# A decoder block: both branches ahead of the attention, the last block's first gate and up inside its last cycles, statistics spread over four cycles

**Trace summary.** The page is one execution under the profiler, slowest core; times in us unless marked ns, Lnnn a source line. Parts: engine busy times, 40 slices in busy tenths (PEclk is TensorE's granted clock), DMA queues, the critical chain, the costliest instruction groups (busy, mean ns, idle before and its releaser), DMA issues.

```text
span 734.8 us, 12334 instructions
## 1 busy us (share of the span) xinstructions
PE 711.3 (97%) x4082; PEld 554.5 (75%) x4082; DVE 523.6 (71%) x848; ACT 408.0 (56%) x747; POOL 95.5 (13%) x88
## 2 busy tenths in 40 slices
PE   9999999999999999999999999999999999999993
PEld 6788888888888888777667778876766647888882
DVE  6656578567776775766987786586699958677765
ACT  6342332324345666766776676666668754454542
POOL 2000000056001900000000000000022002303703
PEclk9999999999999999999999999999999999999997
DMA  8456542346665756576998875677697523433541
GB/s 280 172 193 223 163 167 71 116 156 205 204 223 192 247 186 205 179 230 233 297 322 289 257 257 177 200 230 228 221 302 267 188 95 115 164 129 130 178 151 60
DMA packets 70681, 145.10 MB, mean 197 GB/s; under 512 B 7920, under 2 KB 8192, under 8 KB 69984
## 3 DMA queue, kind: packets, MB, share of 16 engines
q1 hardware_dynamic: 69200, 137.26, 56.4%
q0 software_dynamic: 1200, 6.70, 2.4%
q10 hardware_dynamic: 224, 0.39, 0.2%
HBM read 142.23 MB, written 2.10 MB: 196 GB/s over the span
## 4 chain that ended last, share of the span: by engine, by line
PE 85%; DVE 6%; DMA 3%; issue 2%; ACT 2%; POOL 1%; SPq 0%; ACTq 0%; DVEq 0%; POOLq 0%
PE bank L561 39%; PE acc L561 17%; PE acc L870 7%; PE bank L772 7%; PE bank L737 6%; PE bank L848 6%; DMA wv<-wvh 1%; DMA a_raw<-a 1%; PE bank L750 1%; PE bank L594 1%; DMA b_raw<-b 1%; DVE score L1579 1%; DVE neg_max L1585 1%; DVE row_sum L1593 1%; PE bank L799 1%
## 5 line engine op out<-in xcount | busy, mean ns | idle before, releaser
L1320 DVE TENSOR_TENSOR a_lo<-a_raw,a_hi 128x1024 fp32r<-128x1024 f32 (+3 forms) x47 | 58.0, 1235 | 79.0 <-ACT a_hi L1032 71.5
L561 PE MATMUL bank<-feat_hi,a_hi 128*128 128x512 f32 x260 | 101.8, 392 | 0.2 <-DVE a_lo L1320 0.2
L561 PE MATMUL bank<-feat_lo,a_hi 128*128 128x512 f32 x260 | 101.2, 389 | 0.0
L561 PE MATMUL acc<-b_hi,tile_hi 128*128 128x512 f32 x224 | 87.9, 392 | 1.6 <-DVE tile_lo L1320 1.6
L561 PE MATMUL acc<-b_hi,tile_lo 128*128 128x512 f32 x224 | 87.2, 389 | 0.0
L870 PE MATMUL acc<-u_sb,prob_t 32*128 32x512 f32 x512 | 73.1, 639 | 1.6 <-ACT u_sb L1225 1.5
L1049 ACT ACTIVATE tile_hi<-pair 128x512 fp32r<-128x512 f32 x54 | 33.9, 629 | 69.5 <-DVE pair L1382 40.6
L772 PEld LDWEIGHTS bank<-t_ring,xn 128*128 128x128 f32 x512 | 62.1, 192 | 8.5 <-issue 7.2
L461 POOL TENSOR_SCALAR scale<-moments 128x4 f32<-128x4 f32 (+1 forms) x9 | 2.6, 287 | 504.5 <-DVEq L1455 504.3
L561 PE MATMUL bank<-feat_hi,a_lo 128*128 128x512 f32 x172 | 67.0, 389 | 0.0
L1192 ACT ACTIVATE t_ring<-bank 128x512 f32<-128x512 f32 x64 | 38.2, 596 | 50.7 <-PE bank L737 50.4
(11 more groups left out here) (160 smaller groups left out, 1681.7 us busy)
## 6 DMA issues: line engine op xcount, KB each, us to landing
wq<-wqn SPq DMA_DIRECT2D x64, 256.0 KB, 3.1
wqi<-ax SPq DMA_DIRECT2D x64, 256.0 KB, 3.8
wv<-wvh SPq DMA_DIRECT2D x64, 256.0 KB, 4.2
wo<-bx SPq DMA_DIRECT2D x64, 256.0 KB, 4.2
a_raw<-w SPq DMA_DIRECT2D x22, 512.0 KB, 3.9
wk<-ax SPq DMA_DIRECT2D x43, 256.0 KB, 3.8
a_raw<-a SPq DMA_DIRECT2D x21, 512.0 KB, 5.5
b_raw<-b SPq DMA_DIRECT2D x34, 256.0 KB, 2.7
```

The costliest lines, as they stand in the source:

```text
L561: mm = pe.matmul(out_ap, w, x, start=start and k == 0, stop=stop and k == len(products) - 1, skip_group_check=True)
L1320: return dve.tensor_tensor(out_ap, whole, high, ALU.subtract)
```

**Timings so far.**

| What | Value |
|---|---|
| median of 3 runs | 734.25 us (733.9 to 735.08) |
| profiled execution, span | 734.8 us |
| TensorE (PE) busy | 711.3 us, 97% |
| VectorE (DVE) busy | 523.6 us, 71% |
| ScalarE (ACT) busy | 408.0 us, 56% |
| GpSimd (POOL) busy | 95.5 us, 13% |
| 545 to 560 us: PE busy, DVE busy | 12.94 us, 14.38 us |
| 560 to 600 us: PE busy, DVE busy | 37.68 us, 33.60 us |
| granted TensorE clock, 0 to 670 us | 1.00 |

**Task.**

```python
x = layernorm(x + poly_mlp(x) + silu(x @ Wg1.T) * (x @ Wu1.T) @ Wd1.T)   # 8 x 128 tokens of 512
h = rmsnorm(x)                              # cross attention, 32 heads of 128
score = (h @ w_q.T) @ (ctx @ w_k.T).T + position_bias        # masked, softmax
x = layernorm(x + (x + softmax(score) @ (ctx @ w_v.T) @ w_out.T))
gate = (x @ Wg.T) * ag                      # Wg, Wu, Wd hold only -1, 0 and 1
up = (x @ Wu.T) * au
x = layernorm(x + (silu(gate) * up) @ Wd.T * ad)
```

**Patch.** TensorE reads the flag of the low bits ahead of the attention, which now also exists with and without the low pass. In the version without, the gate and the up of the last block's first tile leave out the pass over the weights' rest, and they run in cycles 61 and 62; the up stood behind the loop before. The last gathering of the features moves from cycles 54, 57, 58, 59 to 57, 58, 59, 60. The statistics of the second half run one token tile per cycle in cycles 50 to 53. The scan takes three pieces a step in the first half, not two, and ends two steps earlier in the second, and the reduction that makes the flag goes ahead of GpSimd's second normalisation. On ScalarE the first silu of the last block moves into cycle 63.

```diff
-FEATURES_2 = {HN - 10: 0, HN - 7: 1, HN - 6: 2, HN - 5: 3}
-LOAD_30, GATE_30 = HN - 6, HN - 4
+FEATURES_2 = {HN - 7: 0, HN - 6: 1, HN - 5: 2, HN - 4: 3}
+LOAD_30, GATE_30, UP_30 = HN - 6, HN - 3, HN - 2
-SCAN_STEPS = {(0, f): 2 for f in range(PEEL1, F1 - 1)} | {(1, f): 3 for f in range(2, F1 - 1)}
+SCAN_STEPS = {(0, f): 3 for f in range(PEEL1, F1 - 1)} | {(1, f): 3 for f in range(2, F1 - 3)}
...
# GpSimd
-            pool.wait_ge(xn_ok, C)
-            normalise(1)
             pool.wait_ge(top_ok, 1)
             pool.partition_all_reduce(piece_all[:, 1:2], piece_all[:, 0:1], P, ...max).then_inc(all_ok, 1)
             pool.wait_ge(all_ok, 1)
             pool.tensor_copy(low_flag[:], piece_all[:, 1:2]).then_inc(flag_ok, 1)
+            pool.wait_ge(xn_ok, C)
+            normalise(1)
...
# TensorE
-            def attention(few):
+            def attention(few, low):
...
+                    if low and n == HN - 1:
+                        gate_up_30()
...
-                    if n == GATE_30:
+                    if not low and n == GATE_30:
                         pe.wait_ge(feat_lo_ok, C)
-                        gate(A30, A30 % 2, 0, HALVES * F1, last=True)
+                        gate(A30, A30 % 2, 0, HALVES * F1, low=False, last=True)
+                    if not low and n == UP_30:
+                        pe.wait_ge(added_ok, HN)
+                        up(A30 % 2, 0, HALVES * F1, low=False, last=True, into=bank[2])
...
-                pe.wait_ge(added_ok, HN)
-                up(A30 % 2, 0, HALVES * F1, last=True, into=bank[2])
-                pe.wait_ge(u_ok, HN)
+                gate(A30 + 1, (A30 + 1) % 2, 0, HALVES * F1 + 1, low=low, last=True)
                 weigh(HN - 1)
...
-            def streamed():
-                pe.wait_ge(flag_ok, 1)
-                has_low = pe.value_load(low_flag[0:1, 0:1], min_val=0, max_val=LOW_BITS)
+            def streamed(few):
                 with pe.If(has_low < 1):
+                    attention(few, False)
                     last_block(False)
                 with pe.Else():
+                    attention(few, True)
                     last_block(True)
...
+            pe.wait_ge(flag_ok, 1)
+            has_low = pe.value_load(low_flag[0:1, 0:1], min_val=0, max_val=LOW_BITS)
...
# ScalarE, at the head of cycle n; the same silu stood behind the loop
+                if n == HN - 1:
+                    silu(A30, HALVES * F1, True, 0)
...
# VectorE, first block
+                    if (h, f) == (1, F1 - 3):
+                        dve.wait_ge(piece_free, SCANS)
+                        dve.tensor_reduce(piece_all[:, 0:1], piece_top[:], AX_X, ALU.max).then_inc(top_ok, 1)
...
# VectorE, attention; split_a(A30) now stands behind the loop
-                if n == 3 * BLOCK + 4:
-                    split_a(A30, A30 % 2)
...
-                if n == 3 * BLOCK + 2:
-                    variances(2)
+                if 3 * BLOCK + 2 <= n < 3 * BLOCK + 2 + TT:
+                    if n == 3 * BLOCK + 2:
+                        dve.wait_ge(operand_ok, 2 * TT)
+                        dve.wait_ge(acc_read, (NORMALISED[2] + 1) * TT)
+                    t = n - 3 * BLOCK - 2
+                    step(dve.bn_stats(stats[:, t, :], resid[:, TT + t, :]))
+                    if t == TT - 1:
+                        take_aggregates()
```

More of the change, by code:

```diff
@@ L887, in features, with gate_up_30 @@
                     transposes(p, c, bank[0], src)
+                def gate_up_30():
+                    pe.wait_ge(feat_lo_ok, C)
+                    pe.wait_ge(added_ok, HN)
+                    gate(A30, A30 % 2, 0, HALVES * F1, last=True)
+                    up(A30 % 2, 0, HALVES * F1, last=True, into=bank[2])
                 for n in range(-LEAD_K, HN + 1):
@@ L958, in last_block @@
                 s0 = HALVES * F1
-                gate(A30 + 1, (A30 + 1) % 2, 0, s0 + 1, low=low, last=True)
                 up((A30 + 1) % 2, 0, s0 + 1, low=low, last=True)
@@ L1009, in _ @@
             many_keys = pe.value_load(keys_flag[0:1, 0:1], min_val=0, max_val=1)
+            pe.wait_ge(flag_ok, 1)
+            has_low = pe.value_load(low_flag[0:1, 0:1], min_val=0, max_val=LOW_BITS)
             with pe.If(many_keys < 1):
-                attention(True)
-                streamed()
+                streamed(True)
             with pe.Else():
-                attention(False)
-                streamed()
+                streamed(False)
         @block.scalar
@@ L1273, in step3 @@
                      f + (s0 + h * F3), last_block=True, f=f, split_next=split_next)
-            silu(A30, s0, True, 0)
-            split_b(T30, T30 % 2)
             copy_turned(HN - 1)
             copy_outer(HN - 1)
+            split_b(T30, T30 % 2)
             act.wait_ge(hidden_ok, s0 + 1)
@@ L1436, in residual, with take_aggregates @@
                         dve.tensor_tensor(normed[:, t, :], acc[t][:], ad_sb[:], ALU.mult).then_inc(acc_read, 1)
-            def take_moments(half):
-                for t in range(TT):
-                    step(dve.bn_stats(stats[:, t, :], resid[:, half * TT + t, :]))
+            def take_aggregates():
                 after_steps()
@@ L1444, in take_moments @@
                 after_steps()
+                dve.sem_inc(moments_ok, 1)
             def variances(p):
@@ L1453, in variances @@
                     dve.wait_ge(acc_sum, TT)
-                take_moments(HALF_OF_PART[NORMALISED[p]])
-                dve.sem_inc(moments_ok, 1)
+                for t in range(TT):
+                    step(dve.bn_stats(stats[:, t, :], resid[:, HALF_OF_PART[NORMALISED[p]] * TT + t, :]))
+                take_aggregates()
             dve.memset(table_in[:], 0.0).then_inc(table_in_ok, 1)
@@ L1601, in _ @@
             dve.wait_ge(tile_lo_ok, T30)
-            dve.wait_ge(piece_free, SCANS)
-            dve.tensor_reduce(piece_all[:, 0:1], piece_top[:], AX_X, ALU.max).then_inc(top_ok, 1)
             dve.wait_ge(mask_ok, GH + 1)
@@ L1648, in step3 @@
                      f + (s0 + h * F3), last_block=True, f=f, split_next=split_next, before=before, behind=behind)
+            split_a(A30, A30 % 2)
             split_a(A30 + 1, (A30 + 1) % 2)
```

**After the run.** New time over old: 0.9973, so close to no change.

The kernel after the change takes 732.72 us (median of 11 runs, 731.54 to 733.89); the kernel before, timed in the same way, takes 735.08 us (11 runs, 733.9 to 735.97). The ratio is 0.9973, with a 95% interval of 0.9965 to 0.9982: 2.0 to 2.4 us faster, where 3.9 us were forecast. The time lies just inside the range, but the gain is little more than half of what was said. A second timing of the same kernel gave 0.9968 (0.9956 to 0.998), which is the 2.4 us.

A forecast was written before the change was run, and what follows sets the result against it. TensorE was taken as the bound, busy 711.3 us of 734.8; 734.25 - 1.8 (rest pass) - 1.8 (statistics) - 1.0 (holes) - 0.5 (residual) + 1.0 (scan) = 730.1, stated as 730.4 us, range 728.4 to 732.8.

The forecast's parts named there:

- The burst of statistics: Second half's statistics: one 2.46 us VectorE burst left a 1.61 us TensorE hole; four parts, without a_lo, give 1.8 us back.
- The pass over the weights' rest left out: First gate and up of the last block: 8 matmuls fewer at 0.24 us each, 1.8 us off.
- The place of gate and up, and the later residual: Last attention cycles: gate and up fill two, about 1 of 3 us holes closes; residual meeting first down later, 0.5 us.
- The silu ahead of the last copies: Last cycles, slower case: ScalarE's silu table holds the last values copy; with late normalisation and scan 735.5 us; slower 0.05.
- GpSimd's normalisation: Slower case: statistics four cycles later make this 10 us work late for the features, holes move; 735.5 us; slower 0.05.
- The scan: Step before the mask burst: one more piece (0.42 and 0.69 us) where a_lo is released at the last moment, 1.0 us lost.
- The branch ahead of the attention: Ahead of the attention: flag ready, scan ends near 204.5 us, reduction 7.4 us, TensorE arrives near 221 us; no visible cost.

**Why the prediction was right in direction and too large in size.**

**The main cause.** The kernel became faster by 2.0 to 2.4 us of 735 for two reasons. The hole of 1.61 us in TensorE's work behind VectorE's burst of statistics closed, and the end of the attention became 2.32 us shorter. There the first gate and up of the last block leave out the pass over the weights' rest, eight matmuls, which gave 0.9 us when it was left out alone. And they stand in cycles 61 and 62, so that TensorE waits less behind the loop; that and the earlier silu gave the other 1.42 us. Against this the scan costs 1.05 us at the mask burst. With the burst put back alone, the ratio to the kernel before is 0.9998 and not 0.9973, so the spreading is worth 1.8 us. With the gate, the up and the silu put back alone, it is 1.0018, 3.3 us more than after. But these 3.3 us can't be added to the 1.8: part of them is a collision with the last gathering of the features, which the change had moved to cycle 60.

**The burst of statistics: right.** It was forecast that a burst of 2.46 us on VectorE makes a hole of 1.6 us on TensorE, and that one quarter per cycle, with VectorE's split of a weight tile (a_lo, 1.2 us) gone from there too, gives 1.8 us back. In the trace the four cycles of this stretch are 2.05 us shorter, of which the spreading is 1.66 us (17.33 us against 18.99 us with the burst put back alone); in the time it is 1.8 us. The other 0.39 us came where a gathering of the features left, and the split that left gave nothing (its cycle takes 5.69 us with it and 5.70 us without). The row named no releaser for the hole, only "issue"; putting the burst back alone brought it back with the same 1.61 us.

**The pass over the weights' rest left out: wrong, the step that failed.** The eight matmuls that the first gate and up lose, 0.23 us each, were counted as 1.8 us, wherever they stood. Left out alone, in the kernel before, they gave a ratio of 0.9995 (0.9986 to 1.0004), which leaves out 1.8 us. The trace has 0.9 us: the gate's four matmuls stood in cycle 60, and at the turn that opens cycle 62 TensorE then waited for VectorE's softmax for 1.54 us and not 0.74 us, so the time went straight back. Only the up's four, behind the loop, counted. The prediction said itself that VectorE is the limit in these cycles, and still took the matmuls at full price. TensorE's 97% busy over the whole span was true and no guide here. The Trainium skill, page "Perfetto Trace Analysis", section "Optimization Strategy", says that the most contended engine can change over the regimes of a kernel; this trace agrees, as at the last turns of the kernel before VectorE holds TensorE for 0.74 and 0.34 us. No run put the rest pass back into the kernel after. There the gate stands in cycle 61, and the turn behind it waits only 0.30 us for VectorE, so of its 0.92 us about 0.6 us would count; this is an estimate from these two numbers.

**The place of gate and up, and the later residual: right in size, not in the way.** They were forecast as 1.0 and 0.5 us. Step by step, the traces take 28.72 us from TensorE's turn of head 59 to VectorE's second product of silu and up in the last block in the kernel before, 27.82 us without the rest pass, and 26.40 us in the kernel after: 1.42 us for the place, the residual and the silu together, although one gathering of features of 0.5 us moved in. No run separates these three. The forecast had holes close in the last cycles, but there TensorE's waits grew: from the turn of head 59 to that of 63 the second trace of before has 14.27 us and after has 16.23 us, 1.96 us more, while the matmuls that moved in and out make up 1.4 us (1.8 for the up, 0.5 for the features, less 0.9 for the gate's rest pass). The fourth copy of the features on VectorE, 0.68 us, stands between two softmaxes there, and the turn behind it comes 4.65 us after the one before it, not 4.05 us as without the rest pass alone. The gain came behind the loop, where the up is gone and the first eight matmuls with the down weights go at full pace: in the kernel before they took 2.54 us, as their accumulators came free one by one from VectorE's residual, and in the kernel after 1.81 us. TensorE's timelines, the second of before and that of after, the first of these matmuls and the first one behind them:

```profile
607.74 0.47 PE L561 MATMUL acc<-b_hi,tile_hi 128*128 128x512 f32 x1
610.28 0.50 PE L561 MATMUL bank<-last_hi,a_hi 128*128 128x512 f32 x1
...
606.07 0.39 PE L561 MATMUL acc<-b_hi,tile_hi 128*128 128x512 f32 x1
607.88 0.39 PE L561 MATMUL bank<-last_hi,a_hi 128*128 128x512 f32 x1
```

**The silu ahead of the last copies.** It was feared that its table would hold the values copy. The trace of after shows it: the table load takes 1.28 us and the silu 0.69 us from 593.56 us on, and the copies of cycle 63 follow. VectorE has the last probabilities ready at 595.2 us, but the turn that needs them and the values copy starts at 596.62 us, just behind that copy.

```profile
593.56 1.28 ACT L1064 ACT_TABLE_LOAD   x1
594.86 0.69 ACT L1064 ACTIVATE gated<-bank,const 128x512 f32<-128x512 f32 x1
...
595.92 0.60 ACT L1226 ACTIVATE v_sb<-bank 128x512 f32<-128x512 f32 x1
596.53 0.60 ACT L1233 ACTIVATE u_sb<-bank 128x512 f32<-128x512 f32 x1
```

Little came of it: this turn starts 1.25 us after TensorE's last pair of products before it (595.37 us), and 1.01 us after it in the kernel before, so 0.2 us. The Trainium skill, page "ScalarE: Activation LUTs", section "What ACT_TABLE_LOAD costs", puts a switch of tables at 1283 ns for the load and 1380 ns for a drain. This trace agrees on the load and not on the drain: the silu starts 0.02 us behind the load and the exponential ended 0.02 us ahead of it, so here the switch costs ScalarE 1.3 us.

**GpSimd's normalisation: in time.** It was feared that, with the statistics finished later, it would be late for the features. It ends at 566.8 us in the kernel after, and the first gathering stands at 569.7 us with no wait.

**The scan: right at the mask burst, and one cost left out.** One more piece of 0.42 and 0.69 us before the mask burst was to cost 1.0 us, since the split of weights behind the burst already released TensorE at the last moment. TensorE waits 1.05 us for it. With that piece moved to the last scanning step of the second half this wait is gone from the trace (10.64 us and not 11.70 us between the two products around it), and the ratio to the kernel before is 0.9957, 0.8 to 1.2 us better than the two timings of after, with intervals that overlap. What the forecast left out is the first scanning step, where the third piece's load goes ahead of the weights that ScalarE waits for: over the first nine tiles of the first half that comes to 0.1 to 0.6 us.

**The branch ahead of the attention: right.** The flag was there at 204.7 us, 0.8 us after VectorE's part, where the prediction allowed 7.4 us for the reduction, and TensorE came for it 17 us later. No hole appeared there, nor ahead of the last block in the kernel before.

**The rest: open.** Forecast was a gain of 3.9 us. Of what is missing, 0.9 us are the gate's four matmuls, 0.1 to 0.6 us the first scanning step, and 0.2 us appeared behind VectorE's second product of silu and up in the last block. All stretches with the change add up to 2.5 to 3.0 us, the time gives 2.0 to 2.4 us. The start could account for the difference: the first product lies at 36.12 and 36.97 us in two traces of after, at 36.31 and 35.36 us in two of before, and over all eleven traces it runs from 35.25 to 37.46 us, depending on when the first loads land. Code that never runs was one candidate. Two more copies of the attention in a dead branch gave 1.0003 (0.9994 to 1.0012), and the kernel after with the extra copies taken out gave 0.9961 beside 0.9968 for the kernel after itself. Whether some tenths belong to the change, or all to chance, these runs do not say.

**What to carry to other kernels.**

Price a removed matmul by the stretch in which it stands: where another engine sets the length of the cycles, it only makes the next wait longer, whatever the share of busy time says. Before the gains of filling holes and of leaving matmuls out are added, check that they do not come out of the same wait. Look at what stands ahead of a burst on the second engine: one small operation put in front of it costs its full time if the burst already ends at the last moment, and the same operation can be cheap at another place. Ask also whether its load goes ahead of one that another engine waits for. And take a second trace of the kernel before: here 1.5 us of a difference of 4.0 us were one execution's.

**What the runs showed of the hardware that was not expected.**

The first stretch of the kernel, 36 us long, differs by about 1 us between two executions of the same code (36.31 and 35.36 us before), as the first loads of 256 KB land at other times, while the busy stretch from VectorE's first to its ninth product of silu and up repeats to 0.01 us (66.12 us in four traces of the kernel before and its variants). A branch of TensorE on a loaded value with the flag ready showed no hole, neither ahead of the last block nor ahead of the attention. A table switch on ScalarE cost 1.3 us, with 0.02 us between the last exponential and the load and 0.02 us between the load and the silu.
